# Order of loads and of generated weights in a hypernetwork adapter

**Profiler page.** The page is one execution under the profiler, slowest core; times in us unless marked ns, Lnnn a source line. Parts: engine busy times, 40 slices in busy tenths (PEclk is TensorE's granted clock), DMA queues, the critical chain, the costliest instruction groups (busy, mean ns, idle before and its releaser), DMA issues.

```text
span 253.9 us, 1957 instructions
## 1 busy us (share of the span) xinstructions
PE 200.5 (79%) x768; PEld 56.8 (22%) x768; DVE 128.8 (51%) x194; ACT 12.2 (5%) x17; POOL 0.2 (0%) x4
## 2 busy tenths in 40 slices
PE   0576449936981995999999998977777897899993
PEld 0000011201110120444333322221221222133440
DVE  0165614642562266000222249966667866789983
ACT  0000000000000000620150040000000000000000
POOL 0000000000000000000000000000000000000000
PEclk9998757985896599799999999999999999999998
DMA  6999999999999999999999869999999999995997
GB/s 247 426 423 418 428 421 422 418 427 419 425 431 413 418 400 429 422 430 419 423 418 425 324 212 422 364 421 428 427 425 426 428 427 425 430 423 232 422 401 305
DMA packets 14265, 101.86 MB, mean 401 GB/s; under 512 B 1712, under 2 KB 1712, under 8 KB 2864
## 3 DMA queue, kind: packets, MB, share of 16 engines
q1 hardware_dynamic: 10944, 83.89, 79.9%
q10 hardware_dynamic: 3312, 17.85, 17.0%
HBM read 84.95 MB, written 16.78 MB: 401 GB/s over the span
## 4 chain that ended last, share of the span: by engine, by line
PE 49%; DMA 47%; DVE 2%; issue 0%; SPq 0%
PE main_ps L124 22%; DMA ring<-wdu 22%; DMA ring<-wdd 21%; PE gen_ps L114 15%; PE main_ps L136 11%; DMA x_sb<-x 4%; DVE turned L179 1%; DVE wu L186 1%; DVE x_sb L212 0%; SPq L86 0%
## 5 line engine op out<-in xcount | busy, mean ns | idle before, releaser
L114 PE MATMUL gen_ps<-ring,small_sb 128*32 128x512 f32 x512 | 78.7, 692 | 45.6 <-DMA ring<-wdd 26.6
L179 DVE STREAM_TRANSPOSE turned<-gen_ps 128x512 f32<-128x512 f32 x64 | 45.8, 716 | 106.0 <-PE gen_ps L114 105.9
L124 PE MATMUL main_ps<-x_sb,neck 128*128 128x512 f32 x128 | 66.1, 651 | 2.6 <-DMA x_sb<-x 2.6
L136 PE MATMUL main_ps<-neck,wu 128*128 128x512 f32 x128 | 61.3, 612 | 0.7 <-DVE wu L186 0.7
L212 DVE SCALAR_TENSOR_TENSOR x_sb<-main_ps,small_sb,x_sb 128x512 f32<-128x512 f32 x64 | 45.7, 744 | 1.8
L124 PEld LDWEIGHTS main_ps<-x_sb,neck 128*128 128x128 f32 x128 | 23.7, 201 | 47.9 <-issue 47.9
L114 PEld LDWEIGHTS gen_ps<-ring,small_sb 128*32 128x32 f32 x512 | 10.7, 114 | 103.9 <-DMA ring<-wdd 50.0
L136 PEld LDWEIGHTS main_ps<-neck,wu 128*128 128x128 f32 x128 | 22.3, 189 | 40.1 <-issue 26.8
L186 DVE SCALAR_TENSOR_TENSOR wu<-turned,base 128x256 f32<-128x256 f32 x32 | 19.1, 597 | 1.1
L186 DVE SCALAR_TENSOR_TENSOR neck<-turned,base 128x256 f32<-128x256 f32 x32 | 19.1, 596 | 1.1
L228 ACT ACTIVATE neck<-main_ps,small_sb 128x512 f32<-128x512 f32 x16 | 10.9, 687 | 34.6 <-PE main_ps L124 34.6
## 6 DMA issues: line engine op xcount, KB each, us to landing
ring<-wdd SPq DMA_DIRECT2D x32, 1024.0 KB, 9.4
ring<-wdu SPq DMA_DIRECT2D x32, 1024.0 KB, 13.5
x_sb<-x SPq DMA_DIRECT2D x8, 1536.0 KB, 12.4
out<-x_sb ACTq DMA_DIRECT2D x12, 1024.0 KB, 8.8
x_sb<-x SPq DMA_DIRECT2D x4, 1024.0 KB, 19.7
out<-x_sb ACTq DMA_DIRECT2D x7, 512.0 KB, 4.5
wu<-bases ACTq DMA_DIRECT2D x1, 1024.0 KB, 10.3
out<-x_sb ACTq DMA_DIRECT2D x2, 256.0 KB, 3.2
```

The source lines that it names most:

```text
L114: last = nc.tensor.matmul(gen_ps[g % GEN_BANKS][QUAD * j:QUAD * j + QUAD, :], cond_t, ring[:, g % RING, j * BANK:(j + 1) * BANK], start=Tr ...
L124: mm = nc.tensor.matmul(main_ps[b % ACC_BANKS][:, :], neck[:, b, c * NECK:(c + 1) * NECK], x_sb[:, c, b, :], start=(c == 0), stop=(c == DC ...
L136: nc.tensor.matmul(main_ps[acc_bank_of_up(u)][:, :], wu[:, c % 2, b, :], neck[:, b, :], start=True, stop=True).then_inc(up_done, 1)
L179: nc.vector.transpose(turned[:, g % GEN_BANKS, :], gen_ps[g % GEN_BANKS][:, :])\
```

**Starting point.**

| | before |
|---|---|
| time, median of 3 | 256.75 us (256.38 to 256.86) |
| the profiled execution's own time, and its span | 255.69 us, 253.9 us |
| moved by DMA, mean rate over the span | 101.86 MB, 401 GB/s |
| rate in most of the 40 slices | 418 to 431 GB/s |
| TensorE matmuls busy | 200.5 us (79%) |
| VectorE busy | 128.8 us (51%) |
| ScalarE busy | 12.2 us (5%) |
| chain that ended last | PE 49%, DMA 47%, DVE 2% |
| generate of one tile, four up matmuls (chain, near the end) | 1.00 us, 1.91 us |
| transpose, scaling (mean of one) | 716 ns, 597 ns |
| TensorE wait for Wdd and Wdu tiles | 45.6 us |

**Computes.**

```python
# x: 16 x 512 x 512, h_lang: 16 x 128, DIM = 512, BN = 128, all float32
dWd = ((h_lang @ Wdd.T + bdd) * DELTA_SCALE).reshape(B, BN, D)
dWu = ((h_lang @ Wdu.T + bdu) * DELTA_SCALE).reshape(B, D, BN)
Wd_b = Wd + dWd
Wu_b = Wu + dWu
down = jax.nn.relu(jnp.einsum('bld,bnd->bln', x, Wd_b) + bd)
up = jnp.einsum('bln,bdn->bld', down, Wu_b) + bu
return x + up
```

**Change tried.** x of each chunk of the first wave is issued ahead of the chunk's last two tiles. x of the second wave's third chunk goes ahead of the first up tiles, and x of the third wave is issued ahead of the fifth up tile. TensorE generates the first eight up tiles in two pairs and one group of four, each between whole chunks of down matmuls. The held stores wait for the count of generated tiles that also lets the last load be issued, instead of for the landing of that load.

```diff
             for c in range(DCH):
                 for k in range(CH_TILES):
+                    if k == CH_TILES - 2:
+                        load_x(0, c)
                     load_tile(c * CH_TILES + k)
-                    if k == 0 and c > 0:
-                        load_x(0, c - 1)
-            load_x(0, DCH - 1)
             load_x(1, 0)
             load_x(1, 1)
+            load_x(1, 2)
             load_tile(TILES)
-            load_x(1, 2)
             load_tile(TILES + 1)
             load_x(1, 3)
-            for c in range(DCH):
-                load_tile(TILES + 2 + c)
+            load_x(2, 0)
+            load_tile(TILES + 2)
+            load_tile(TILES + 3)
+            for c in range(1, DCH):
                 load_x(2, c)
-            for k in range(2 + DCH, TILES):
+            for k in range(4, TILES):
                 load_tile(TILES + k)
...
-            for b in range(*WAVES[0]):
-                down(0, DCH - 1, b)
-            for c in range(DCH):
-                for b in range(*WAVES[1]):
-                    down(1, c, b)
-                if c >= 2:
-                    generate(TILES + c - 2)
-            for c in range(DCH):
-                for b in range(*WAVES[2]):
-                    down(2, c, b)
-                generate(TILES + 2 + c)
-            for k in range(2 + DCH, CH_TILES):
+            def down_chunk(w, c):
+                for b in range(*WAVES[w]):
+                    down(w, c, b)
+
+            def generate_two(k):
                 generate(TILES + k)
+                generate(TILES + k + 1)
+
+            down_chunk(0, 3)
+            down_chunk(1, 0)
+            down_chunk(1, 1)
+            generate_two(0)
+            down_chunk(1, 2)
+            down_chunk(1, 3)
+            generate_two(2)
+            down_chunk(2, 0)
+            down_chunk(2, 1)
+            down_chunk(2, 2)
+            generate_two(4)
+            generate_two(6)
+            down_chunk(2, 3)
...
-            act.wait_ge(tile_loaded[RING - 1], 16 * (2 * TILES // RING))
+            act.wait_ge(generated, 2 * TILES - RING)
             for b in range(0, BATCH, GROUP):
                 store(DCH - 2, b, GROUP)
```

**After the run.** The edit cost 1.3% of the run time.

| | before | after |
|---|---|---|
| time, median of 4 | 256.56 us (253.81 to 256.86) | 259.04 us (258.6 to 260.27) |
| ratio, 95% interval | | 1.0132 (1.0082 to 1.0182) |
| profiled execution's own time, span | 255.69 us, 253.9 us | 258.86 us, 257.1 us |
| mean rate over the span | 401 GB/s | 396 GB/s |
| chain that ended last | PE 49%, DMA 47% | PE 37%, DMA 59% |

The account below looks back on a forecast made before the run. The prediction took transfers to bound the kernel for most of its length (240 of 253.9 us); 5.6 - 0.3 + 0.4 - 0.5 = 5.2 us took 256.75 to 251.5. It predicted 251.3 us, range 249.3 to 254.3.

Parts of the forecast that it names:

- The 4 us of slack of the last tiles: Tail: early stores share the queues with the last two tiles, which have some 4 us of slack; 0.5 us allowed.
- The queues stay full, 5.6 us: Second and third wave's down matmuls: x queued early and slots freed in pairs keep queues full; nearly all 5.6 us gained.
- The later start, 2.2 us: First down matmul after the last down-weight tile: that tile's generate, transpose and scaling start it about 2.2 us later on TensorE.
- A shorter queue before the last store, 0.4 us: Tail: filling the transfer gap at 228 us early leaves less queued before the last store, worth perhaps 0.4 us.
- The way to slower that the forecast named: TensorE drops to its lower clock between paired generates, early stores delay last tiles by 3 us: about 259 us; slower 0.06.
- The sum: Whole kernel: full queues 5.6, later start -0.3, shorter store queue +0.4, early stores -0.5; 5.2 us gained, 256.75 becomes 251.5.

**Why the prediction was wrong.**

The main cause of the slowdown is that the held stores go out with the last load and take transfer rate from the last two weight tiles. The changed kernel took 259.04 us. With the stores put back behind the last tile's landing, and the rest of the change kept, it took 255.59 us, against 255.75 us of the kernel before beside it (ratio 1.0002); with only the early release added to the kernel before it took 258.19 us, ratio 1.0106. In the trace of the changed kernel TensorE waits 1.11 and 1.93 us for the last two tiles, in a tail where it never waited before, and its last generate starts at 236.23 instead of 232.83 us. That explains why the kernel is slower; why it is not faster is the other failed step, a gain of 5.6 us that did not come.

**The 4 us of slack of the last tiles: wrong, and what made the kernel slower.** The prediction let the early stores share the queues with the last two tiles, gave these tiles some 4 us of slack and allowed 0.5 us for the collision. It took the tiles as landed when the transfer rate fell, at 228 us, against the last use at 232.83 us. But the kernel before had a marker of the real landing: its held stores waited for just that, and they were issued at 231.13 us. The slack of the last tile was 1.70 us; the one before it was issued at 219.26 us, landed 9.3 us later and was used at 229.92 us, with 1.4 us of slack. Added to the kernel before, the early release cost 2.4 us by the medians; in the changed kernel it cost 3.4 us. There the last load took 13.6 us from issue to landing, against 8.8 before. From 226 to 231.3 us the loads' queue moved 1.08 MB in 148 packets and the stores' queue 1.11 MB in 149, at about 420 GB/s in sum, so the loads had half of the full rate. The Trainium skill, in "DMA: Bandwidth & Descriptors", section "Queues, rings and completion order", says that each DMA engine takes turns between the queues it has work for, packet by packet; the equal counts agree with that. With a single early store the last load took 11.2 us from issue to landing, against 8.6 with none, longer by about the time of the store's own bytes.

**"The queues stay full, 5.6 us": wrong, and the larger part of the miss.** The change was to keep the transfer queues full while the down matmuls run, and the whole gain came from that. Behind it stood a count, not printed in the prediction, of 0.45 us for a down matmul. It read the row of the chain before, `PE main_ps x12` in 5.35 us, as twelve matmuls, but a down matmul leaves two records, and one takes 0.87 us. Eighteen of them before the first up tile take 15.7 us, where 0.45 us each gives 8.1. The first two up tiles therefore gave up their slots at about 123 to 124 us, the fifth to eighth only from 147.7 us on, when the queues had run dry at 144 us; 145 to 150 us moved 62 GB/s. By the rates, the dry time from 140 to 165 us is 5.9 us, against 5.7 before. The first up matmuls, forecast near 151 us, started at 155.52, later than the 154.01 of before. With the middle four generates moved between earlier chunks of down matmuls, and the stores held, the dry time from 140 to 170 us shrank from 6.1 to 4.5 us and the time from 255.59 to 254.41 us. That agrees with most of what is taken from the hole reaching the end, though TensorE's own work was the chain over that stretch too; this change took nothing from it.

**The later start, 2.2 us: right in kind, too small.** The forecast let the block of down matmuls behind the last down tile start 2.2 us later, for one tile's generate, transpose and scaling, and took only 0.3 us off the gain. The block started at 106.22 instead of 101.65 us, 4.6 us later. While the x in front of the last two tiles came in, TensorE idled 4.05 us. Then its granted clock was 0.50 from 100 to 105 us, the lower of its two levels (1.2 GHz), and two generates took 1.94 and 1.91 us instead of 1.0. The kernel before did these generates at 1.00 and met the lower level later, inside the block, after an idle of 2.65 us. The windows of the changed kernel and, behind the dots, of the kernel before (the clock is the third number from the end):

```profile
100.00:105.00 5.00, 4.77 (x18) 0.70 (x10) 1.48 (x3) 0.00 (x0) 0.00 (x0) 0.50 1.02 432
105.00:110.00 5.00, 3.78 (x9) 1.82 (x10) 1.82 (x3) 2.55 (x4) 0.00 (x0) 0.97 1.01 425
...
100.00:105.00 5.00, 3.35 (x5) 1.50 (x6) 1.09 (x2) 1.96 (x3) 0.00 (x0) 0.74 1.01 430
105.00:110.00 5.00, 5.00 (x12) 2.19 (x11) 0.00 (x0) 3.33 (x6) 0.00 (x0) 0.92 1.01 426
```

Done alone on the kernel before, this reordering cost 2.2 us by the medians, 3.1 us by the ratio of 1.0121. In the changed kernel part of the later start is paid back: from the block's start to the first up matmuls passed 49.3 us, against 52.4 before and 50.7 with the reordering of x alone. So 1.7 us of the 3.1 come with the reordering itself, as the spell of lower clock now lies ahead of the block, and the other 1.4 us with the order of the generates, where a last chunk of down matmuls covers transposes of the last up tiles. That the cost and the gain of the rest cancel is an inference from the traces; the order of the generates was not timed without the reordering of x.

**"A shorter queue before the last store, 0.4 us": not shown.** From the last VectorE instruction's end to the end of the span passed 3.4 us instead of 3.6, but it was 3.4 us as well with the stores held again.

**The way to slower that the forecast named,** at a chance of 0.06, had two parts, TensorE dropping to its lower clock between the paired generates and early stores that hold up the last tiles by 3 us, and its 259 us was met. The early stores did it alone, with the last generate 3.4 us late. The clock's part did not happen: the granted clock was 1.00 in every stretch of 5 us from 110 to 255 us. So the number was met by one of two causes, in part by luck.

**The sum** 5.6 - 0.3 + 0.4 - 0.5 gives 5.2 us and 251.5 us; the last line of the forecast has 251.3 without a reason for the difference.

**What to carry to other kernels.**

Bytes at the tail are not free to move forward: here one store of 1.05 MB released beside the last load delayed it by about the time of the store's own bytes, 2.6 us, and only the slack between a load's landing and its use could absorb that. Read the landing from whatever waited for it, not from the moment the rate falls. And before counting instructions in a trace, compare the records of a group with the instructions that the source issues; a unit cost off by two moved every slot release of this forecast.

Where generates free the slots of a ring, look at the longest stretch without a release, not at their mean spacing. Pairing the releases gathered the dry time into one hole (5.7 and 5.9 us); moving them earlier shortened it (6.1 to 4.5 us) and moved the rest.

**What the hardware showed that was not expected.**

The landing of the last load trails the fall of the rate. In the kernel before, the windows view has, by the microsecond:

```profile
227.00:228.00 1.00, 1.00 (x9) 0.16 (x8) 0.91 (x2) 0.00 (x0) 0.00 (x0) 1.00 1.00 410
228.00:229.00 1.00, 1.00 (x7) 0.51 (x4) 0.82 (x2) 0.00 (x0) 0.00 (x0) 1.00 0.79 320
229.00:230.00 1.00, 1.00 (x7) 0.24 (x9) 1.00 (x2) 0.00 (x0) 0.00 (x0) 1.00 0.28 115
230.00:231.00 1.00, 1.00 (x9) 0.16 (x9) 0.80 (x2) 0.00 (x0) 0.00 (x0) 1.00 0.06 25
```

and the wait for the landing ended at 231.13 us: some 2.5 us from the beginning of the fall to the landing, with little moved in the last of them (25 GB/s). In the changed kernel it trails too, beside full queues: after 233 us the loads' queue moved only 0.06 MB more, and the last load landed at 236.18 us.

The kernel before also scatters more than its differences from some of these variants: 253.68 to 257.1 us in 19 runs, while the variant with earlier generates and held stores stayed within 254.0 to 254.63 us in 10. What makes the difference in scatter was not looked into.
